# Causal attention: three banks for the shifted scores, one for the weighted values, and the causal triangle cleared on GpSimd

## The diff under test

The shifted scores use three PSUM banks instead of two, in the order of the units. The bank for it comes from the weighted values, which had one for each chunk of queries and now share one; so `weigh` of a chunk's first key tile waits until ScalarE has copied out the chunk before (`keep_out`), and that copy moves two exponentials earlier, behind the second one of key tile 1. The mask matmul of the shifted scores (L639) is gone with its mask. In its place GpSimd sets the triangle of the exponentials to zero in SBUF, once for each of the eight diagonal key tiles of an iteration and for its four heads together (`clear`, 128 partitions x 512 float32 values), and `weigh` of a diagonal tile waits for it. On GpSimd's queue the clears stand before, between and behind the cuts of the maxima and the copy of the values (`fill`). The mask matmul of the first scores (L620) stays.

```diff
--- before.py
+++ after.py
@@ -470,8 +470,7 @@
         k_rows = [sb(f"k{i}", [P, G0, S], BF) for i in range(2)]
         values = [sb(f"v{i}", [P, TPB, G0, 32]) for i in range(2)]
         above = sb("above", [P, P], BF)
-        below = sb("below", [P, P], BF)
-        mask32 = [sb(f"mask32{i}", [P, P]) for i in range(2)]
+        mask32 = sb("mask32", [P, P])
         part_max = [sb(f"pm{i}", [P, 2, G0 * TPC, 2]) for i in range(2)]
         neg_max = [sb(f"nm{i}", [P, G0 * TPC]) for i in range(2)]
         max_row = [sb(f"mr{i}", [G0 * TPC, P]) for i in range(2)]
@@ -494,10 +493,13 @@
         ones_set, masks_set, v_set, v_ready = sem("on"), sem("ms"), sem("vs"), sem("vr")
         s1_ready, s1_free, nm_ready, nmT_ready, nmT_step, max_sent = (sem(n) for n in ("s1", "f1", "nm", "nt", "ns", "mx"))
         s2_ready, p_ready, pv_done, o_copied, oT_ready, o_step = (sem(n) for n in ("s2", "pr", "pv", "oc", "ot", "os"))
-        nm_step, max_kept = sem("nq"), sem("mk")
+        nm_step, max_kept, cleared = sem("nq"), sem("mk"), sem("cl")
         pool_past = sem("pp")
-        BANK_S1, BANK_S2, BANK_PV, BANK_T = 0, SCORES, SCORES + 2, SCORES + 4
+        RING = 3
+        BANK_S1, BANK_S2, BANK_PV, BANK_T = 0, SCORES, SCORES + RING, SCORES + RING + 1
         later = lambda it: not isinstance(it, int) or it > 0
+        diagonal = lambda c, kt: c * TPC <= kt < (c + 1) * TPC
+        NDIAG = 2 * TPC
 
         def iterations(engine, body):
 
@@ -553,12 +555,10 @@
             @block.gpsimd
             def _(pool):
 
-                for k, (dst, mult, step) in enumerate(((above, 1, -1), (below, -1, 1))):
-                    nc.gpsimd.memset(mask32[k][:, :], 0.0).then_inc(masks_set, 1)
-                pool.wait_ge(masks_set, 2)
-                for k, (dst, mult, step) in enumerate(((above, 1, -1), (below, -1, 1))):
-                    nc.gpsimd.affine_select(out=dst[:, :], in_=mask32[k][:, :], compare_op=ALU.is_ge, fill=MASKED,
-                                            base=0, pattern=[[step, P]], channel_multiplier=mult).then_inc(masks_set, 1)
+                nc.gpsimd.memset(mask32[:, :], 0.0).then_inc(masks_set, 1)
+                pool.wait_ge(masks_set, 1)
+                nc.gpsimd.affine_select(out=above[:, :], in_=mask32[:, :], compare_op=ALU.is_ge, fill=MASKED,
+                                        base=0, pattern=[[-1, P]], channel_multiplier=1).then_inc(masks_set, 1)
 
                 for side in range(2):
                     nc.gpsimd.memset(values[side][:, :, :, :], 0.0).then_inc(v_set, 1)
@@ -590,18 +590,32 @@
                         pool.wait_ge(nmT_step, 10 * it + 5 * c + 1 + n)
                         pool.sem_inc(pool_past, 1)
 
+                def clear(it, c, kt):
+
+                    pool.wait_ge(p_ready, it * NU + BASE[c] + (kt + 1) * G0 + RING)
+                    pool.sem_inc(pool_past, 1)
+                    lo = kt * P - c * CH
+                    block = probs[pv_of(c, kt) % 3][:, :, lo:lo + P]
+                    nc.gpsimd.affine_select(out=block, in_=block, compare_op=ALU.is_ge, fill=0.0, base=0,
+                                            pattern=[[0, G0], [1, P]], channel_multiplier=-1).then_inc(cleared, 1)
+
                 fill(0, 0)
                 fill(1, 1)
                 cut(0, 0)
 
                 def body(it, side, follow):
+                    clear(it, 0, 0)
                     cut(it, 1)
                     if follow and later(it):
                         pool.wait_ge(pv_done, NPV * it)
                         pool.sem_inc(pool_past, 1)
                         fill(it + 1, 1 - side)
+                    for kt in range(1, TPC):
+                        clear(it, 0, kt)
                     if follow:
                         cut(it + 1, 0)
+                    for kt in range(TPC, TPB):
+                        clear(it, 1, kt)
 
                 iterations(pool, body)
 
@@ -629,40 +643,37 @@
                 def shifted_score(it, side, c, kt, h, u):
 
                     pe.wait_ge(p_ready, it * NU + u + 1)
-                    bank = BANK_S2 + u % 2
+                    bank = BANK_S2 + u % RING
                     q0 = max(c * CH, kt * P)
                     n = (c + 1) * CH - q0
-                    diag = q0 == kt * P
-                    last = nc.tensor.matmul(ps[:, bank, 0:n], k_rows[side][:, h, kt * P:(kt + 1) * P],
-                                            q_rows[side][:, c, h, q0 - c * CH:CH], start=True, stop=not diag)
-                    if diag:
-                        last = nc.tensor.matmul(ps[:, bank, 0:P], g["ident_bf"][:, :], below[:, :],
-                                                start=False, stop=True)
-                    last.then_inc(s2_ready, 1)
+                    nc.tensor.matmul(ps[:, bank, 0:n], k_rows[side][:, h, kt * P:(kt + 1) * P],
+                                     q_rows[side][:, c, h, q0 - c * CH:CH], start=True, stop=True).then_inc(s2_ready, 1)
 
                 def weigh(it, side, c, kt):
 
-                    pe.wait_ge(p_ready, it * NU + BASE[c] + (kt + 1) * G0 + 2)
+                    pe.wait_ge(p_ready, it * NU + BASE[c] + (kt + 1) * G0 + RING)
+                    if diagonal(c, kt):
+                        pe.wait_ge(cleared, NDIAG * it + kt + 1)
                     if kt == 0:
                         if c == 0:
                             pe.wait_ge(v_ready, it + 1)
                         pe.wait_ge(o_copied, 2 * it + c + 1)
                     lo = max(0, kt * P - c * CH)
                     for h in range(G0):
-                        last = nc.tensor.matmul(ps[32 * h:32 * h + 32, BANK_PV + c, lo:CH], values[side][:, kt, h, :],
+                        last = nc.tensor.matmul(ps[32 * h:32 * h + 32, BANK_PV, lo:CH], values[side][:, kt, h, :],
                                                 probs[pv_of(c, kt) % 3][:, h, lo:CH], start=(kt == 0),
                                                 stop=(kt == KT[c] - 1))
                     last.then_inc(pv_done, 1)
 
                 def turn_out(it, c):
-                    pe.wait_ge(o_copied, 2 * it + 3 + c)
+                    pe.wait_ge(o_copied, 2 * it + 2 + c)
                     for j in range(TPC):
                         t = c * TPC + j
                         last = nc.tensor.transpose(ps[:, BANK_T, j * P:(j + 1) * P], oT[:, t * P:(t + 1) * P],
                                                    g["ident"][:, :])
                     last.then_inc(oT_ready, 1)
 
-                pe.wait_ge(masks_set, 4)
+                pe.wait_ge(masks_set, 2)
                 for c in range(2):
                     pe.wait_ge(rows_loaded[0][c], LOADED)
                     for n_ in range(len(U[c])):
@@ -721,14 +732,14 @@
             @block.scalar
             def _(act):
                 nc.scalar.preload_act_table_set("exp_and_others")
-                act.sem_inc(p_ready, 2)
-                act.sem_inc(o_copied, 2)
+                act.sem_inc(p_ready, RING)
+                act.sem_inc(o_copied, 1)
                 act.sem_inc(oT_ready, 2)
 
                 def keep_out(it, c):
                     act.wait_ge(pv_done, NPV * it + pv_of(c, KT[c]))
                     act.wait_ge(oT_ready, 2 * it + c + 1)
-                    nc.scalar.activation(oT[:, c * CH:(c + 1) * CH], ps[:, BANK_PV + c, :],
+                    nc.scalar.activation(oT[:, c * CH:(c + 1) * CH], ps[:, BANK_PV, :],
                                          ACT.Copy).then_inc(o_copied, 1)
 
                 def keep_max(it, c):
@@ -750,7 +761,7 @@
                             lo = max(0, kt * P - c * CH)
                             for h in range(G0):
                                 act.wait_ge(s2_ready, it * NU + u + 1)
-                                nc.scalar.activation(probs[pv_of(c, kt) % 3][:, h, lo:CH], ps[:, BANK_S2 + u % 2, 0:CH - lo],
+                                nc.scalar.activation(probs[pv_of(c, kt) % 3][:, h, lo:CH], ps[:, BANK_S2 + u % RING, 0:CH - lo],
                                                      ACT.Exp, scale=HD0 ** -0.5).then_inc(p_ready, 1)
                                 u += 1
                                 if kt == 1 and h == 0:
@@ -758,10 +769,11 @@
                                         keep_max(it, 1)
                                     elif follow:
                                         keep_max(it + 1, 0)
-                            if kt == 1 and c:
-                                keep_out(it, 0)
-                            elif kt == 1 and later(it):
-                                keep_out(it - 1, 1)
+                                if kt == 1 and h == 1:
+                                    if c:
+                                        keep_out(it, 0)
+                                    elif later(it):
+                                        keep_out(it - 1, 1)
 
                 iterations(act, body)
                 keep_out(NIT - 1, 1)
```

## The program it belongs to

```python
q = _gelu(jnp.concatenate([q_c, q_r], axis=-1)).reshape(b, s, H, HD).transpose(0, 2, 1, 3)
k = _gelu(jnp.concatenate([k_c, k_r], axis=-1)).reshape(b, s, H, HD).transpose(0, 2, 1, 3)
scale = 1.0 / math.sqrt(HD)
scores = jnp.einsum('bhqd,bhkd->bhqk', q, k) * scale
causal = jnp.triu(jnp.ones((s, s), dtype=bool), k=1)
scores = jnp.where(causal[None, None], -jnp.inf, scores)
attn = jax.nn.softmax(scores, axis=-1)
out = jnp.einsum('bhqk,bhkd->bhqd', attn, v)
```

## The kernel as it stood

| | before |
|---|---|
| median of 3 runs | 2825.13 us (2823.86 to 2831.29) |
| profiled execution, its own time | 2828.16 us |
| span of the profiled execution | 2826.3 us |
| granted TensorE clock, mean | 0.94 |
| TensorE matmul busy (PE) | 2342.5 us (83%) |
| VectorE busy (DVE) | 1932.1 us (68%) |
| ScalarE busy (ACT) | 1334.3 us (47%) |
| GpSimd busy (POOL) | 966.8 us (34%) |
| exponentials of the attention (L753) | 768, from 150.3 us to 695.8 us (start of the last) |

### One profiled run, no edit

One profiled execution on the slowest core, in us unless ns is written; L12 is line 12 of the kernel. 1 busy time (PEld: TensorE's weight loads), 2 busy tenths in 40 slices (PEclk: granted clock), 3 DMA queues, 4 the chain that ended last, 5 costly groups with the idle time before them and its releaser, 6 DMA issues. The chain is left out here.

```text
span 2826.3 us, 45571 instructions
## 1 busy us (share of the span) xinstructions
PE 2342.5 (83%) x14122; PEld 1155.5 (41%) x14170; DVE 1932.1 (68%) x2984; ACT 1334.3 (47%) x2845; POOL 966.8 (34%) x791
## 2 busy tenths in 40 slices
PE   6499999998489999968577777766999887999877
PEld 3134444443333333323123232323666543666643
DVE  6777777773544444458898889876888634888833
ACT  3256666666232222225554545534666523666622
POOL 3411111110200000023666666645666323666511
PEclk9799999999689999989799999987999998999999
DMA  4400000000000000000000000010111100111101
GB/s 142 96 13 27 26 23 23 23 26 4 12 0 0 0 0 0 0 0 1 0 1 0 1 0 0 0 59 18 31 28 31 24 0 5 31 28 32 28 4 30
DMA packets 45029, 54.17 MB, mean 19 GB/s; under 512 B 8400, under 2 KB 36048, under 8 KB 44496
## 3 DMA queue, kind: packets, MB, share of 16 engines
q1 hardware_dynamic: 44880, 52.26, 6.8%
HBM read 25.63 MB, written 9.44 MB: 12 GB/s over the span
## 5 line engine op out<-in xcount | busy, mean ns | idle before, releaser
L786 DVE TENSOR_REDUCE at_pm<-ps 128x1 f32<-128x512 f32 (+3 forms) x768 | 391.8, 553 | 126.2 <-PE ps L617 79.9
L753 ACT ACTIVATE at_p<-ps 128x512 f32<-128x512 f32 (+3 forms) x768 | 350.2, 488 | 193.3 <-PE ps L639 145.8
L1493 POOL TENSOR_TENSOR sc_seen<-hT 128x1024 f32<-128x1024 f32 x128 | 301.0, 2352 | 186.6 <-DVE hT L1549 150.6
L1549 DVE TENSOR_TENSOR_SCAN hT<-sc_decay,ps 128x1024 f32<-128x1024 f32 x128 | 292.6, 2286 | 19.3 <-ACT sc_decay L1457 13.5
L1394 PE MATMUL ps<-sc_seen,ident 128*128 128x512 f32 x512 | 263.6, 639 | 36.7 <-POOL sc_seen L1493 26.9
L617 PE MATMUL ps<-at_k,at_q 125*128 125x512 bf16 (+3 forms) x768 | 252.1, 331 | 42.9 <-DMA at_k<-qk_parts 34.6
L1103 ACT ACTIVATE mi_gate<-ps,w_odd 128x512 f32<-128x512 f32 (+1 forms) x136 | 93.4, 687 | 331.5 <-PE ps L1062 315.3
L636 PE MATMUL ps<-at_q,at_k 128*128 128x512 bf16 (+3 forms) x720 | 234.6, 327 | 17.3 <-ACT at_p L753 6.9
L1462 ACT ACTIVATE hT<-ps 128x1024 f32<-128x1024 f32 x128 | 131.0, 1023 | 221.3 <-POOL sc_seen L1493 128.7
L1870 ACT ACTIVATE la_p<-ps,la_nm 128x128 f32<-128x128 f32 x512 | 182.0, 381 | 112.8 <-DVE la_nm L1928 112.8
L1120 DVE SCALAR_TENSOR_TENSOR mi_up<-ps,w_odd,mi_gate 128x512 f32<-128x512 f32 x128 | 96.1, 751 | 183.5 <-ACT mi_gate L1103 183.5
(11 more groups left out here) (287 smaller groups left out, 4880.1 us busy)
## 6 DMA issues: line engine op xcount, KB each, us to landing
la_vs<-la_v SPq DMA_DIRECT2D x128, 128.0 KB, 2.3
qk_parts<-pj_piece SPq DMA_DIRECT2D x56, 128.0 KB, 2.4
w_odd<-in_w_l1f SPq DMA_DIRECT2D x1, 4361.0 KB, 13.4
at_k<-qk_parts SPq DMA_DIRECT2D x32, 128.0 KB
w_odd<-in_w_l0f SPq DMA_DIRECT2D x1, 3313.5 KB, 15.8
at_q<-qk_parts SPq DMA_DIRECT2D x32, 96.0 KB
resid<-in_x SPq DMA_DIRECT2D x4, 512.0 KB, 7.4
at_q<-qk_parts SPq DMA_DIRECT2D x32, 64.0 KB
```

The lines of the kernel that those rows point to most:

```text
L753: nc.scalar.activation(probs[pv_of(c, kt) % 3][:, h, lo:CH], ps[:, BANK_S2 + u % 2, 0:CH - lo], ACT.Exp, scale=HD0 ** -0.5).then_inc(p_rea ...
L786: nc.vector.tensor_reduce(part_max[side][:, c, h * TPC + qt % TPC, k0 // CH:k0 // CH + 1], ps[:, BANK_S1 + u % SCORES, 0:n], axis=AX.X, op ...
L1493: nc.gpsimd.tensor_tensor(seen[n % 2][:, :], state[n % 2], c_rows[n % 2], ALU.mult).then_inc(weighed, 1)
L1549: nc.vector.tensor_tensor_scan(state[n % 2], decay[n % 2][:, :], flat(BANK_PUSH), 0.0, ALU.mult, ALU.add).then_inc(scanned, 1)
```

## Forecast, written ahead of the run

The prediction took TensorE and ScalarE to hold each other up in the attention, with two banks too few. Its terms, 27 + 32 - 24, were put at a gain of some 35 to 40 us: 2787 us, within 2755 to 2816 us.

## On the chip

Change in run time: -0.79%.

The changed kernel takes 2803.81 us (median of 4 runs, 2799.79 to 2807.68), the one before 2824.86 us (2823.86 to 2831.29). The ratio is 0.9921 with a 95% interval from 0.99 to 0.9942: faster by 21 us, 16 to 28 us by the interval. The profiled execution of the changed kernel took 2799.79 us, with a span of 2798.1 us against 2826.3 us before, so this pair differs by 28.2 us.

The account below looks back on a forecast made before the run.

Parts of the forecast that it names:

- the mask matmul: Shifted scores in the attention: removing 512 mask matmuls, each about 0.05 us of TensorE's time, saves about 27 us.
- the third bank: Shifted scores: ScalarE works through nearly three exponentials while TensorE weighs a tile; 1.5 to 2.5 us an iteration, 24 to 40 us.
- new waits: Attention: TensorE's waits for GpSimd's clears and the shared bank take back 1 to 2 us an iteration, 16 to 32 us.
- The waits for the shared bank: Weighted values: each chunk's first weighting waits for the copy out, up to 1 us twice an iteration, partly covered by ScalarE.
- way to the other side: Attention: clears and shared bank stop TensorE 4.5 us an iteration, old idle stays; adds 45 us, 2870 us; chance of slower 0.08.

## Looking back

### Why the prediction was right, and where its sum was off

The forecast was a gain of 38 us, 2787 us with a range of 2755 to 2816 us. The kernel took 2803.81 us, ratio 0.9921 (0.99 to 0.9942): the direction and the range hold, but the gain is 21 us, little more than half of the 38. In the attention itself it is 30.5 us in the profiled pair (545.5 to 515.0 us from the first to the last exponential).

**The main cause of the gain is the third bank for the shifted scores.** With the banks rearranged and the mask matmul kept, the kernel took 2800.06 us against 2830.61 us (ratio 0.9892, 0.9875 to 0.9908), and the attention 514.0 us, 1.0 us less than with the whole change. With that kernel set back from three banks to two for the shifted scores, and nothing else, the attention took 546.2 us, so the third bank is worth 32.2 us. Exchanging the mask matmul for GpSimd's clears of the triangle brought nothing: without the clears and without the mask the attention took 500.8 us, so the mask costs 13.2 us and the clears 14.2 us.

The forecast summed three terms: 27 us for the mask matmul, 32 us (24 to 40) for the third bank, less 24 us (16 to 32) taken back by new waits. That is 35 us; the 2787 us stand for 38.

- *The third bank: right in size, half right in reason.* The banks together bring 31.5 us. Sharing the bank of the weighted values alone, with two banks for the scores, cost 0.7 us. The forecast's reason was that ScalarE would no longer starve while TensorE weighs the values of a tile. By ScalarE's rows at most 14.5 us are of that kind (idle before the exponentials 193.3 us before, 178.8 us with the banks alone). About as much, 13.7 us, shows as something it did not name: more exponentials start before the one ahead has ended, so the busy time, which counts an overlap once, fell from 350.2 to 336.5 us at nearly unchanged mean duration (488 and 490 ns). This split is read from the rows; no run tried the two apart.

  The Trainium skill, Perfetto Trace Analysis, Optimization Strategy, says that the same gap repeating on an engine may mean that there are too few buffers for the next tile. The trace agrees: TensorE's weight loads and matmuls of the shifted scores waited 177.0 us for ScalarE with two banks and 97.3 us with three, the mask matmul kept.

- *The mask matmul: the mis-sized term, 13.2 us in place of 27.* The forecast multiplied its step on TensorE's queue, 0.05 us, by 512 (25.6 us, put at 27), as if TensorE never waited. It is worth 13.2 us with two banks as well as with three. With two banks, TensorE's waits for ScalarE grew from 177.0 to 196.2 us when the mask was taken out, part of it under running matmuls. With three banks and neither mask nor clears, TensorE's matmuls waited 6.9 us longer for VectorE than with the mask (4.6 to 11.5 us), 4.0 us longer for the copy out of the shared bank (5.4 to 9.4 us) and 1.1 us longer for exponentials (2.4 to 3.5 us), 12.0 of the 14 us that are missing. The part of VectorE has an experiment behind it: with row maxima over half the columns the mask cost 6.9 us more than the clears, with full maxima 1.0 us less, a shift of 8 us. The part of the copy is read from the waits alone.

- *The new waits: right in kind, charged too high.* The clear took 636 ns, as estimated (0.6 to 0.7 us), and TensorE stood about 1 us once in an iteration for a clear that GpSimd did only behind the cut of the maxima, as forecast: 14.0 us over 16 waits, of which the last, 0.7 us, lies behind the last exponential; the run without the clears gave back 14.2 us. The waits for the shared bank, forecast at up to 1 us twice in an iteration, were 9.4 us over 31, 0.3 us each. What they cost beside a third bank was not tried by itself, since all eight banks of the kernel's PSUM tile are in use and the sharing can't be undone without taking a bank from another use; the 31.5 us hold it already.

The errors partly cancel: 14 us too much for the mask, about 9 us too much charged (14.2 + 0.7 in place of 24, below its 16 to 32). With the measured terms the sum is 32.2 + 13.2 - 14.2 - 0.7, the 30.5 us of the attention. That the forecast's 35 us came so near is in part luck.

Between the attention and the whole kernel lie the later stages, which the change does not touch: the spans of the two profiled executions differ by 28.2 us, the medians by 21 us. What follows the last exponential took 2130.5 us before, at a mean granted clock of 0.940, and 2132.7 us after, at 0.938; over the profiled executions of all eight kernels it went from 2124.7 us at 0.942 to 2136.8 us at 0.935. The run of the changed kernel that was profiled was the fastest of its four, at a mean granted clock of 0.938; the others had 0.932 to 0.935. The kernel before spreads over 17 us in the same manner (2818.36 us at 0.946, 2835.44 us at 0.934), and the kernel with the banks alone, whose attention is within 1.0 us of the changed one's, was 30.6 us faster than the kernel before run beside it. So the 9 us between 21 and 30 are read as the clock's, which is not shown: the clocks of the runs of the kernel before that stand beside the changed kernel's are not on record. No run shows that the change lowered the clock.

The forecast's way to the other side, clears and shared bank stopping TensorE for 4.5 us an iteration, did not come: TensorE's own waits for the two were 23.4 us in 16 iterations, 1.5 us each.

What bounds the attention after the change is partly VectorE: halving the columns of its row maxima took 19.7 us off (515.0 to 495.3 us). The weight loads of the first scores wait 65.5 us for it, where they waited 18.6 us before (from the first exponential on 50.7 us and 3.9 us). The kernel before was not run with half the columns, so that VectorE did not bound it too is read from these waits. The Trainium skill, Perfetto Trace Analysis, Identifying the Most-Contended Engine, says that busy time of matmuls is a poor measure of how near TensorE is to its limit. This case agrees: matmuls were busy 271.5 of 280 us of the attention before, and it still became 30.5 us shorter.

### What to carry to other kernels

When two engines hand tiles to each other and both wait, look first at how many buffers lie between them: one more here was worth all of the gain (31.5 us, where the whole change brought 30.5 us of the attention), while moving work from one engine to another was a wash. Price work taken off a queue by its step only as an upper bound; if the engine's next wait is for another engine, part of the step (here half) turns into more of that wait. And when a step is moved to an engine that does its work in order, find what stands ahead of it in that queue: one clear of eight, behind the cut of the maxima, made nearly all of the clears' cost by TensorE's waits.

### What the runs showed of the hardware

ScalarE's exponentials overlapped more where their scores were ready sooner: four of 128 x 512 from PSUM, of some 599 ns each, took 2.07 us, a step of 0.49 us ((2.07 - 0.60) / 3), where three banks held their scores; with two banks they took 2.16 to 2.23 us. Four of 128 x 128, 278 ns each, took 0.95 us with three banks against 1.28 us with two. GpSimd's affine select in place on 128 x 512 float32 in SBUF took 636 ns (630 to 642 ns over 128 of them).
